# Slice b of the spread copy gets a second place and is loaded a turn ahead; the rotations are loaded first in a turn

**Profiler page.** The page is one execution under the profiler, slowest core; times in us unless marked ns, Lnnn a source line. Parts: engine busy times, 40 slices in busy tenths (PEclk is TensorE's granted clock), DMA queues, the critical chain, the costliest instruction groups (busy, mean ns, idle before and its releaser), DMA issues.

```text
span 1299.9 us, 13930 instructions
## 1 busy us (share of the span) xinstructions
PE 1229.8 (95%) x3892; PEld 727.0 (56%) x3892; DVE 1074.2 (83%) x630; ACT 625.3 (48%) x610; POOL 974.2 (75%) x484
## 2 busy tenths in 40 slices
PE   2769999999999999999999999999999999999999
PEld 1436555555556555556565555555555555655655
DVE  1659889888888988898889888888888888898882
ACT  1325445445545544455554445454544544554473
POOL 6278887787888887887888777798787778874440
PEclk9879999999999999999999999999999999999999
DMA  7946787666678766666787666678666667876610
GB/s 177 225 109 189 207 225 197 184 172 185 182 215 226 208 189 190 182 191 178 222 226 200 185 176 184 174 215 225 200 188 181 172 191 204 226 212 184 184 29 1
DMA packets 70222, 240.74 MB, mean 185 GB/s; under 512 B 16891, under 2 KB 33819, under 8 KB 50086
## 3 DMA queue, kind: packets, MB, share of 16 engines
q1 hardware_dynamic: 59974, 238.01, 65.3%
q0 software_dynamic: 10240, 2.64, 2.3%
HBM read 236.71 MB, written 3.87 MB: 185 GB/s over the span
## 4 chain that ended last, share of the span: by engine, by line
DMA 32%; issue 19%; PE 18%; DVE 12%; SPq 11%; POOL 5%; ACT 1%; DVEq 0%; ACTq 0%; POOLq 0%
DMA x_rot<-x_rows 17%; DMA x_spread<-x_rows 15%; DVE prod L485 11%; SPq L394 8%; PE ps L648 7%; POOL pool_lo L279 3%; POOL gathered L293 3%; PE ps L653 2%; PE ps L655 2%; PE ps L654 2%; DVE own_lo L493 2%; SPq L381 1%; SPq L377 1%; SPq L390 1%; PE ps L638 0%
## 5 line engine op out<-in xcount | busy, mean ns | idle before, releaser
L485 DVE TENSOR_TENSOR prod<-x_spread,ps 128x2048 f32<-128x2048 f32 (+1 forms) x352 | 719.5, 2089 | 102.3 <-DMA x_spread<-x_rows 66.3
L279 POOL TENSOR_TENSOR pool_lo<-prod,pool_hi 128x2048 fp32r<-128x2048 f32 x128 | 585.9, 4577 | 202.7 <-ACT pool_hi L749 202.1
L648 PE MATMUL ps<-prod,w_sb 128*128 128x512 f32 (+1 forms) x1408 | 640.1, 599 | 28.9 <-DVE prod L485 28.5
L648 PEld LDWEIGHTS ps<-prod,w_sb 128*128 128x128 f32 (+1 forms) x1408 | 265.0, 191 | 315.9 <-issue 262.8
L749 ACT ACTIVATE pool_hi<-prod 128x2048 fp32r<-128x2048 f32 x128 | 245.1, 1915 | 374.0 <-DVE prod L485 373.8
L293 POOL DMA_INDIRECT gathered<-table,rows_sb x320 | 338.6, 1058 | 84.9 <-issue 76.8
L653 PE MATMUL ps<-pool_lo,w_hi 128*128 128x512 f32 x512 | 235.3, 460 | 11.6 <-POOL pool_lo L279 11.6
L655 PE MATMUL ps<-pool_hi,w_hi 128*128 128x512 f32 x512 | 201.4, 393 | 0.0
L654 PE MATMUL ps<-pool_hi,w_lo 128*128 128x512 f32 x512 | 200.8, 392 | 0.0
L485 DVE TENSOR_TENSOR prod<-x_rot,ps 117x1536 f32<-117x1536 f32 x64 | 128.7, 2020 | 57.6 <-DMA x_rot<-x_rows 51.8
L749 ACT ACTIVATE own_hi<-prod 117x1536 fp32r<-117x1536 f32 x64 | 108.9, 1701 | 108.5 <-DVE prod L485 108.5
(11 more groups left out here) (57 smaller groups left out, 509.9 us busy)
## 6 DMA issues: line engine op xcount, KB each, us to landing
x_spread<-x_rows SPq DMA_DIRECT2D x288, 256.0 KB, 8.7
x_spread<-x_rows SPq DMA_DIRECT2D x128, 512.0 KB, 8.0
x_rot<-x_rows SPq DMA_DIRECT2D x32, 936.0 KB
x_rot<-x_rows SPq DMA_DIRECT2D x32, 702.0 KB
x_spread<-x_rows SPq DMA_DIRECT2D x32, 384.0 KB
x_spread<-x_rows SPq DMA_DIRECT2D x64, 192.0 KB
x_rep<-x_rows SPq DMA_DIRECT2D x32, 234.0 KB
gathered<-table,rows_sb POOLq DMA_INDIRECT x320, 2.9
```

The source lines that it names most:

```text
L279: nc.gpsimd.tensor_tensor(pool_lo[:, i, 0:end - first, :], prod[:, slot(t, unit), 0:end - first, :], pool_hi[:, i, 0:end - first, :].bitca ...
L485: last = nc.vector.tensor_tensor(prod[0:rows, slot(t, unit), c - first:c - first + m, :], left(rows, c, m), right(rows, c, m), ALU.mult)
L648: mm = nc.tensor.matmul(out_ps, w_native[rows, c - native_first, :], prod[rows, slot(t, unit), c - first, :], start=begin, stop=finish)
```

**Starting point.**

- time, median of 3 runs (lowest to highest): 1295.58 us (1295.34 to 1296.25)
- profiled execution: time / span: 1301.74 us / 1299.9 us
- TensorE (PE) busy: 1229.8 us, 95%
- VectorE (DVE) busy: 1074.2 us, 83%
- GpSimd (POOL) busy: 974.2 us, 75%
- ScalarE (ACT) busy: 625.3 us, 48%
- mean DMA rate: 185 GB/s
- chain that ended last: DMA 32%, issue 19%, PE 18%, DVE 12%, SyncE's queue 11%, POOL 5%
- PE busy, 97 to 136 us: 39.00 of 39.00 us, granted clock 1.00
- PE busy, 600 to 640 us: 39.18 of 40.00 us, clock 1.00, DMA busy share 0.72
- PE waits, 97 to 1252 us, summed over all that it waited for: 21.7 + 2.6 + 1.2 + 0.5 + 0.2 = 26.2 us
- first spread load of the loop issued: 90.16 us

**Computes.**

```python
x0 = xk = e                     # 1024 x 39 fields x 16
for idx, (W, b) in enumerate(((w0, b0), (w1, b1), (w2, b2))):
    z = relu(einsum('bhd,bkd,hks->bsd', x0, xk, W) + b[None, :, None])
    if idx != 2:
        xk = z[:, :64, :]; direct.append(z[:, 64:, :])
    else:
        direct.append(z)
z = sum(concatenate(direct, axis=1), axis=-1)
h = concatenate([z, dense_ctx], axis=1)
h = maximum(h @ W_top1 + b_top1, 0); h = maximum(h @ W_top2 + b_top2, 0)
return h @ W_top3
```

**Change tried.** The spread copy grows by four chunks, and slice b alternates between two places by the parity of the tile. Slice b of tile t + 2 is loaded in turn t, last, after 2b of turn t was formed; the others are still loaded for tile t + 1. The rotations of tile t + 2 are issued first in turn t, once 0b has been formed, and the x0 rows of tile t + 3 are written at the turn's end (before: tile t + 2 at its start). The loops of SyncE and VectorE take two turns a pass. To make room, `ctx_sb` and `wt1c_sb` overlay the passing buffers and are loaded in the last turn.

```diff
--- before.py
+++ after.py
@@ -46,7 +46,9 @@
 SPLIT = [3, 12, 8]
 
 
+
 SPREAD = {"b": (0, 4), "a": (12, 16), "c": (8, 12), "d": (4, 8), "e": (16, C1)}
+EVEN_B = C1
 SLICE = {"1a": "b", "1b": "a", "1c": "c", "1d": "d", "1e": "e",
          "2a": "a", "2b": "b", "2c": "c", "2d": "d", "2e": "e"}
 
@@ -155,9 +157,7 @@
         b1_sb = sb("b1_sb", [P, 1])
         b2_sb = sb("b2_sb", [P, 1])
         z = sb("z", [P, 2, BATCH])
-        ctx_sb = sb("ctx_sb", [3 * CTX, BATCH])
         wt1_sb = sb("wt1_sb", [P, 2, H1])
-        wt1c_sb = sb("wt1c_sb", [3 * CTX, H1])
         wt2_sb = sb("wt2_sb", [P, M1, H2])
         wt3_sb = sb("wt3_sb", [P, M2])
         bt1_sb = sb("bt1_sb", [P, M1])
@@ -176,7 +176,7 @@
             x0_rot = passing.enter_context(
                 nc.sbuf_tensor("x0_rot", [GP, C0, TILE], F32))
             x0_spread = passing.enter_context(
-                nc.sbuf_tensor("x0_spread", [P, C1, TILE], F32))
+                nc.sbuf_tensor("x0_spread", [P, C1 + UNIT, TILE], F32))
 
 
         z_hi = sb("z_hi", [P, 2, BATCH], F32R)
@@ -188,6 +188,9 @@
         h1_lo0 = sb("h1_lo0", [P, M1, BANK], F32R)
         h1 = sb("h1", [P, M1, BANK])
         h1_lo1 = sb("h1_lo1", [P, M1, BANK], F32R)
+
+        ctx_sb = sb("ctx_sb", [3 * CTX, BATCH])
+        wt1c_sb = sb("wt1c_sb", [3 * CTX, H1])
         h1_hi, h1_lo = (h1_hi0, h1_hi1), (h1_lo0, h1_lo1)
 
         own_hi_flat = own_hi[:, :, :].rearrange("p u n -> p (u n)")
@@ -222,6 +225,7 @@
         x0_written = [sem("x0_written_" + half) for half in ("even", "odd")]
         rep_loaded = sem("rep_loaded")
         rep_ready = sem("rep_ready")
+        rows_in_hbm = sem("rows_in_hbm")
         rot_loaded = {unit: sem("rot_loaded_" + unit) for unit in ("0a", "0b")}
         spread_loaded = {letter: sem("spread_loaded_" + letter) for letter in SPREAD}
         w0_loaded = sem("w0_loaded")
@@ -382,8 +386,9 @@
                                  x0_rows(t, c * TILE, [[TILE, FIELDS], [C0 * TILE, GROUPS], [1, (end - c) * TILE]])
                                  ).then_inc(rot_loaded[unit], 16)
 
-            def load_spread(t, letter):
+            def load_spread(t, letter, half):
                 c, end = SPREAD[letter]
+                shift = EVEN_B - c if letter == "b" and half == 0 else 0
                 if end == C1:
 
                     end -= 1
@@ -391,47 +396,54 @@
                                  ).then_inc(spread_loaded[letter], 16)
 
                 for rows, field in ((MIDDLE, c), (slice(0, P // 4), C1 + c), (slice(3 * P // 4, P), C1 + c)):
-                    sp.dma_start(x0_spread[rows, c:end, :],
+                    sp.dma_start(x0_spread[rows, c + shift:end + shift, :],
                                  x0_rows(t, field * TILE, [[0, rows.stop - rows.start], [1, (end - c) * TILE]])
                                  ).then_inc(spread_loaded[letter], 16)
 
-            def reload_spread(t, letter):
-
+            def reload_spread(t, letter, half):
+
+                ahead = 2 if letter == "b" else 1
                 sp.wait_ge(prod_ready, count(FORMED, t, "2" + letter))
-                load_spread(t + 1, letter)
-
-
-            def reload_rotations(tile, half):
+                load_spread(t + ahead, letter, (half + ahead) % 2)
+
+            def reload_rotations(tile, half, turn):
                 sp.wait_ge(x0_written[half], 8 * WRITES * (tile - half + 2))
+                sp.sem_inc(rows_in_hbm, 1)
+                sp.wait_ge(prod_ready, count(FORMED, turn, "0b"))
                 load_rotations(tile)
 
             write_x0(0, 0)
             sp.wait_ge(x0_written[0], 16 * WRITES)
             load_rotations(0)
             for letter in SPREAD:
-                load_spread(0, letter)
+                load_spread(0, letter, 0)
             write_x0(1, 1)
-            for i in range(3):
-                sp.dma_start(ctx_sb[CTX * i:CTX * (i + 1)], ctx_t).then_inc(top_loaded, 16)
-                sp.dma_start(wt1c_sb[CTX * i:CTX * (i + 1)], wt1[2 * P:, :]).then_inc(top_loaded, 16)
             for dst, src in ((wt1_sb[:], wt1[0:2 * P, :].rearrange("(c p) n -> p c n", p=P)),
                              (wt2_sb[:], wt2.rearrange("(c p) n -> p c n", p=P)),
                              (wt3_sb[:], wt3), (bt1_sb[:], bt1), (bt2_sb[:], bt2)):
                 sp.dma_start(dst, src).then_inc(top_loaded, 16)
-            sp.wait_ge(prod_ready, count(FORMED, START, "0b"))
-            reload_rotations(1, 1)
-
-            def reload(t, half):
-                write_x0(t + 2, half)
-                for letter in SPREAD:
-                    reload_spread(t, letter)
-                reload_rotations(t + 2, half)
-
-            with sp.Fori(0, TILES - 3, 2) as t:
-                for half in range(2):
-                    reload(t + half, half)
-            for letter in SPREAD:
-                reload_spread(TILES - 2, letter)
+            reload_rotations(1, 1, START)
+            sp.wait_ge(x0_written[1], 16 * WRITES)
+            load_spread(1, "b", 1)
+            write_x0(2, 0)
+
+            def reload(t, half, write=True):
+                reload_rotations(t + 2, half, t)
+                for letter in "acdeb":
+                    reload_spread(t, letter, half)
+                if write:
+                    write_x0(t + 3, 1 - half)
+
+            with sp.Fori(0, TILES - 5, 2) as t:
+                reload(t, 0)
+                reload(t + 1, 1)
+            reload(TILES - 4, 0)
+            reload(TILES - 3, 1, write=False)
+            for letter in "acde":
+                reload_spread(TILES - 2, letter, 0)
+            for i in range(3):
+                sp.dma_start(ctx_sb[CTX * i:CTX * (i + 1)], ctx_t).then_inc(top_loaded, 16)
+                sp.dma_start(wt1c_sb[CTX * i:CTX * (i + 1)], wt1[2 * P:, :]).then_inc(top_loaded, 16)
 
             sp.wait_ge(y_ready, NH)
             sp.dma_start(out.rearrange("(h b) a -> a h b", h=NH), y).then_inc(out_written, 16)
@@ -514,19 +526,20 @@
                     products(t, unit, C0_ROWS, chunks_of(x0_rot), same(rep_ps))
                 low_parts(t, "0a", GP)
 
-            def form(t, tile, unit, x, half=None):
+
+            def form(t, tile, unit, x, place=None, half=None):
 
                 letter = SLICE[unit]
                 if x is x1:
                     dve.wait_ge(spread_loaded[letter], (64 if letter == "e" else 48) * (tile + 1))
-                shift = SPREAD[letter][0] - UNITS[unit][1]
+                shift = (EVEN_B if letter == "b" and place == 0 else SPREAD[letter][0]) - UNITS[unit][1]
                 products(t, unit, C1_ROWS, lambda rows, c, m: x0_spread[0:rows, c + shift:c + shift + m, :],
                          same(x), half)
 
-            def form_first(t, tile):
+            def form_first(t, tile, place):
 
                 form(t, tile, "2a", x2, half=0)
-                form(t, tile, "2b", x2)
+                form(t, tile, "2b", x2, place)
                 form(t, tile, "2a", x2, half=1)
 
             def sum_dims(z_out, src):
@@ -544,21 +557,21 @@
             layer0(START, 0)
             dve.wait_ge(x1_ready, 2)
             for unit in ("1a", "1b", "1c", "1d"):
-                form(START, 0, unit, x1)
+                form(START, 0, unit, x1, 0)
             low_parts(START, "1c")
             form(START, 0, "1e", x1)
             stacked_low_parts(START, "1s")
 
             dve.wait_ge(pool_lo_ready, 1)
-            with dve.Fori(0, TILES - 1) as t:
+            def turn(t, half):
                 layer0(t, t + 1)
                 dve.wait_ge(x2_ready, 2 * (t + 1))
-                form_first(t, t)
+                form_first(t, t, half)
                 form(t, t, "2c", x2)
                 form(t, t, "2d", x2)
                 sum01(t)
                 dve.wait_ge(x1_ready, 2 * (t + 2))
-                form(t, t + 1, "1a", x1)
+                form(t, t + 1, "1a", x1, 1 - half)
                 form(t, t + 1, "1b", x1)
                 form(t, t, "2e", x2)
                 form(t, t + 1, "1c", x1)
@@ -568,6 +581,12 @@
                 form(t, t + 1, "1e", x1)
                 sum2(t)
                 stacked_low_parts(t, "1s")
+
+            with dve.Fori(0, TILES - 2, 2) as t:
+                turn(t, 0)
+                turn(t + 1, 1)
+            with dve.Fori(TILES - 2, TILES - 1) as t:
+                turn(t, 0)
             last = TILES - 1
 
             def low(dst, src, hi):
@@ -589,7 +608,7 @@
             z_low_parts(0)
 
             dve.wait_ge(x2_ready, 2 * TILES)
-            form_first(END, last)
+            form_first(END, last, 1)
             for unit in ("2d", "2c", "2e"):
                 form(END, last, unit, x2)
             stacked_low_parts(END, "2s")
```

**Forecast.** TensorE was taken as the bound in steady turns; about 22 of its 26.2 us of waiting would go, plus 1 to 2 us in the first turns, giving 1272 us, 8 in 10 between 1267 and 1281.

**After the run.** The edit cost 7.2% of the run time.

The changed kernel takes 1390.55 us (median of 4 runs, 1381.73 to 1393.98), the kernel before 1295.91 us beside it: ratio 1.0724, 95% interval 1.0674 to 1.0775. It is 7.2% slower; the forecast was 1272 us. The traced execution of the changed kernel took 1393.98 us, that of the kernel before 1301.74 us.

The account below looks back on a forecast made before the run.

Parts of the forecast that it names:

- TensorE is the bound: In the steady turns, 97 to 1252 us, TensorE bounds; it waits 21.7 us for VectorE's native products, 26.2 us for everything.
- nothing would wait for rotations and slice b any more: Steady turns: rotations and b come a turn ahead, so neither can be waited for; VectorE waited 30.0 us for rotations before.
- slice a would land 13.7 us after 0b was formed: Load stream of a turn: behind the rotations, slice a lands at 624.1 us and is needed at 623.85.
- VectorE has the slack for what stays: Steady turns: some 0.4 us of VectorE's 3.1 us of waiting stays per turn; TensorE's waits go, nearly all.
- The way to slower that was named: Slices behind 1.9 MB of rotations land 3 us late, e at 639; turns about 38.0 us, 1310 us; slower: chance 0.04.
- the early start of the first turn: First turns, where the first spread load was issued at 90 us: a gain of 1 to 2 us.
- the other parts cost nothing: Loops of two turns and the moved context loads were to cost nothing on the path.

**Why the prediction was wrong.**

**The main cause.** A turn begins when VectorE has formed 0b, the last product of layer 0; from then on its rotations are free to be reloaded. The rotations were put in front of the slices that are wanted in the same turn, and a rotation load of 117 rows runs on only 13 of the 16 DMA engines. Three engines run ahead, 13 lag, and the slices behind, each spread over all 16, are complete only when the last engine is. The packets get slower too: an 8 KB packet took 585 ns in place of 462. Slice a, the second that layer 1 wants, landed 18.7 us after 0b was formed, and VectorE and then TensorE waited for it. With nothing changed but rotation loads of 112 rows that split over 16 engines (other rows than the layer needs, 4% fewer), the same order and places took 1285.67 us in place of 1390.55.

**That TensorE is the bound and VectorE's waits for loads are what it waits for: right.** With a quarter of the rotation bytes ahead, TensorE waited for nothing between 97 and 1250 us and the kernel took 1270.05 us. The forecast of 1272 us was the time of a kernel whose slices are in time. That it was met there to 2 us is in part luck: it is one run, and the kernel before took 1289.81 us beside it and not the 1295.58 that the forecast started from.

**That nothing would wait for rotations and slice b any more: right.** The waits for rotations, 30.0 us before, are gone from the steady turns.

**That slice a would land 13.7 us after 0b was formed (624.1 less 610.45) and miss its time by some 0.3 us: wrong, and this is the step that failed.** In the turn whose 0b was formed at 614.38 us it landed at 18.1 us, over all turns at 18.7. The term that was mis-sized is the rotations': 1.9 MB at 266 GB/s after 2.8 us of latency are down at 9.8 us, and their last part landed at 14.2 (median), 4.4 of the 5.0 us; slice a came 4.6 us behind it, where 3.9 were forecast. The estimate took 6.1 MB in 23.0 us, 266 GB/s, from a stretch in which the slices came first and the rotations last, and used it for any order. Two things were hidden in that mean. The rotations came last and a gap of some 7 us followed, so that the 13 lagging engines held up nobody and all 16 had time to come level again. And the slices ahead of them ran at 279 GB/s, their engines in step (landings 0.8 us apart); with the lag in front they run at 227. In the turn from 614.38 us the last rotation load landed between 9.3 and 13.5 us after 0b by engine (forecast: all at 9.8), and slice a's parts between 11.3 and 18.1. With loads of 112 rows on 16 engines the rotations were down at 10.4 us, 0.6 from the forecast.

**That VectorE has the slack for what stays: it would have had it for 0.4 us a turn, and not for 5.** From slice a's landing to the next 0b it needs 21.0 us in that turn; with 18.1 us ahead of it a turn is 39.1 us and no longer TensorE's 36.5. Turns were 3.07 us longer than before on the mean, 95 us over 31 turns, as much as the whole loss. TensorE's granted clock fell to half (1.2 GHz) for 3.4 us in six of the 25 steady turns of one trace, but the other 19 average 40.4 us against 37.7 before, so all but 0.3 us of the 3.07 comes without it.

**The way to slower that was named (late slices behind 1.9 MB of rotations, 3 us late, turns of 38.0 us, 1310 us) was the right one, but told by slice e, with too small a size and a chance of 0.04.** Its sum does not come out of the rows either: e at 639, 28.6 us after 0b, and 8.6 us from there to the next 0b without its wait make 37.1 us, not 38.0. The slice that binds is a, some 5 us late. The profile before held the warning: a product of rotations has 117 rows and one of slices 128, and the DMA rate in the turn fell from 279 GB/s (618.45 to 632.45 us) to between 205 and 231 from 634 us on, when the rotations came.

**That the early start of the first turn would give 1 to 2 us: not seen.** From 65 to 97 us TensorE was busy 21.44 of 32 us, before 21.37.

**That the other parts cost nothing: shown within what the runs resolve.** Slice b's second place, its early load, the row writes at the turn's end and the loops of two turns are all in the kernel with a quarter of the rotation bytes, at 1270.05 us in one run.

**What the order alone is worth.** With the rotations back behind e and all else as changed the kernel took 1309.24 us: the slices are then in time (11.9 us of waiting), but the stream begins 6.3 us after 0b in place of 5.2 (medians) and the rotations are waited for 75.5 us. So slice b's second place does not pay in that order either, and why it ends 1.6% above the kernel before is in the main left open.

The Trainium skill, "DMA: Bandwidth & Descriptors", section "Why a DMA increments its semaphore by 16 and not by 1", states that a load is split over the largest number up to 16 that divides the slowest dimension of both sides. The trace agrees: 13 parts for 117 rows and for 104, 16 for 112 and 128. That page would have warned of the lag, though not of slower packets, of which its section says nothing.

**What to carry to other kernels.**

When loads are reordered in one stream, ask for each load on how many DMA engines it runs: a load whose rows don't split by 16 was harmless here at the end of a stream, ahead of a gap, and cost 7.2% in front of slices that are waited for. A mean rate taken over a stretch holds for the order of that stretch only; look at the rate and at the landings by engine of each kind of load. And before you put the less urgent load first, subtract: the deadline of the load behind it must bear the whole of it at the slowest engine's pace.

**What the runs showed of the hardware that was not expected.**

- Behind loads on 13 engines, 8 KB packets take 27% longer (585 against 462 ns; where only slices are loaded 589 against 476) at an equal busy share of the DMA engines (1.03 against 1.00): a high busy share does not say that the bytes move.
- The 13 engines of the last rotation load, with nine rows each, landed between 9.3 and 13.5 us after 0b in one turn; with 128 rows, eight on each of 16 engines, the first landed at 11.6 and the last at 12.1 us (medians).
- 19% fewer rotation bytes on 13 engines cost 63 us against more bytes on 16 (1365.23 against 1302.43 us).
- GpSimd's gathers, small as they are, land a median of 6.9 us after their issue in the changed kernel and 2.9 us before. Some are issued 3 to 5 us after 0b, where the stream had not begun before and now has.
